# Scores of two heads at a time, on two row groups of TensorE

**Trace summary.** How to read it: one execution, slowest core, us unless ns; L and a number is a source line. 1 busy time by engine, 2 the same in 40 slices (tenths; PEclk the granted TensorE clock), 3 DMA queues, 4 the chain that set the end, 5 groups by cost and what they waited for, 6 DMA issues and landing times.

```text
span 1413.7 us, 20934 instructions
## 1 busy us (share of the span) xinstructions
PE 1383.5 (98%) x6732; PEld 633.0 (45%) x6732; DVE 976.1 (69%) x1467; ACT 1077.3 (76%) x1175; POOL 378.3 (27%) x485
## 2 busy tenths in 40 slices
PE   8899999999999999999999999999999999999997
PEld 5333353444444444444444444444444444444445
DVE  6888583667766766776776676677667667767767
ACT  2688668787787778778777877877877787787773
POOL 6211153222212212221221221222122122212207
PEclk9999999999999999999999999999999999999999
DMA  4911033111011101101101110110110111012236
GB/s 126 209 18 31 31 150 129 35 45 46 15 45 45 43 31 45 45 15 45 45 32 43 45 36 24 45 45 30 45 45 29 31 45 45 30 45 69 96 119 238
DMA packets 30451, 82.03 MB, mean 58 GB/s; under 512 B 5634, under 2 KB 10051, under 8 KB 29840
## 3 DMA queue, kind: packets, MB, share of 16 engines
q1 hardware_dynamic: 29904, 81.45, 17.7%
q0 software_dynamic: 512, 0.13, 0.1%
HBM read 61.37 MB, written 19.92 MB: 58 GB/s over the span
## 4 chain that ended last, share of the span: by engine, by line
PE 92%; DVE 3%; ACT 2%; DMA 1%; issue 1%; POOL 1%; SPq 0%; DVEq 0%; ACTq 0%; POOLq 0%
PE banks L1480 27%; PE banks L1495 27%; PE banks L1496 27%; PE banks L1415 2%; PE banks L1313 2%; PE banks L1357 2%; PE banks L1300 2%; PE banks L1428 1%; DVE nmax L1032 1%; PE banks L1461 1%; PE banks L1341 1%; PE banks L1413 1%; ACT banks L712 1%; DVE hres L1127 1%; DMA wreg<-wqkv_T 1%
## 5 line engine op out<-in xcount | busy, mean ns | idle before, releaser
L1127 DVE SCALAR_TENSOR_TENSOR hres<-banks,cur,hres 128x512 f32<-128x512 f32 x864 | 630.0, 748 | 317.5 <-PE banks L1480 316.9
L1495 PE MATMUL banks<-xT,wreg 128*128 128x512 f16 x1792 | 679.4, 379 | 2.7 <-ACT banks L712 1.5
L1496 PE MATMUL banks<-xT,wreg 128*128 128x512 f16 x1792 | 679.2, 379 | 0.0
L712 ACT ACTIVATE banks<-banks,cur 128x1024 f32<-128x1024 f32 x392 | 426.6, 1088 | 156.6 <-PE banks L1496 156.1
L1480 PE MATMUL banks<-zT,wreg 128*128 128x512 f16 x1792 | 533.6, 380 | 0.0
L715 ACT ACTIVATE banks<-banks,cur 128x1024 f32<-128x1024 f32 x392 | 426.7, 1089 | 79.5 <-PE banks L1496 79.1
L1495 PEld LDWEIGHTS banks<-xT,wreg 128*128 128x128 f16 x1792 | 175.0, 98 | 225.5 <-DVE sums L1143 9.9
L1480 PEld LDWEIGHTS banks<-zT,wreg 128*128 128x128 f16 x1792 | 175.5, 98 | 206.3
L1496 PEld LDWEIGHTS banks<-xT,wreg 128*128 128x128 f16 x1792 | 175.3, 98 | 205.0
L557 POOL CAST zT<-sums 128x512 f16<-128x512 f32 x112 | 68.5, 612 | 714.0 <-DVE sums L1143 714.0
L559 POOL TENSOR_TENSOR zT<-sums,zT 128x512 f16<-128x512 f32 x112 | 129.6, 1157 | 9.0
(11 more groups left out here) (163 smaller groups left out, 603.2 us busy)
## 6 DMA issues: line engine op xcount, KB each, us to landing
qst<-gu_q SPq DMA_DIRECT2D x56, 512.0 KB, 3.2
qst<-dn_q SPq DMA_DIRECT2D x28, 512.0 KB, 4.5
hkeep<-hres SPq DMA_DIRECT2D x16, 512.0 KB, 2.7
xT<-hkeep SPq DMA_DIRECT2D x8, 512.0 KB, 7.5
out<-xT SPq DMA_DIRECT2D x16, 256.0 KB, 2.4
qkd<-hres SPq DMA_DIRECT2D x8, 384.0 KB, 4.4
wreg<-hkeep SPq DMA_DIRECT2D x5, 512.0 KB, 8.0
out<-wreg SPq DMA_DIRECT2D x10, 256.0 KB, 2.1
```

Source lines behind the costliest of these rows:

```text
L712: act.activation(bank(0, 2), bank(0, 2), ACT.Copy, scale=cur[:, a, k:k + 1])\
L1127: dve.scalar_tensor_tensor(out=av, in0=ps, scalar=sc, in1=av, op0=ALU.mult, op1=ALU.add)\
L1495: pe.matmul(bank(2 * m + h), w, xT[:, 2 * p + h, k, 0, :], start=(k == 0), stop=False, skip_group_check=k > 0)
L1496: pe.matmul(bank(2 * m + h), w, xT[:, 2 * p + h, k, 1, :], start=False, stop=True, skip_group_check=k > 0)\
```

**Timings so far.**

| what | value |
|---|---|
| median of three runs | 1418.27 us (1414.19 to 1418.34) |
| the profiled execution: own time, span | 1415.56 us, 1413.7 us |
| TensorE busy | 1383.5 us (98%) |
| ScalarE busy | 1077.3 us (76%) |
| VectorE busy | 976.1 us (69%) |
| GpSimd busy | 378.3 us (27%) |
| granted TensorE clock, mean | 0.995 |
| chain that ended last, by engine | TensorE 92%, VectorE 3%, ScalarE 2% |
| first plain scores issued | 35.7 us |
| 82 to 164 us, busy | TensorE 78.23, ScalarE 67.34, VectorE 62.97, GpSimd 11.70 us |

**Computes.**

```python
h = _L0_tok_ref(x, A, B)                                  # 4 x 512 x 1024
h = h + _L0_attn_ref(_layernorm(h), ...)
h = h + _L0_ffn_ref(_layernorm(h), ...)                   # 1024 -> 3584 -> 1024

# in _L0_attn_ref, with H = 8 heads of E = 16 elements, HEAD_DIM = 128
qk = (x @ Wqk_w.T + Wqk_b).reshape(b, n, H, E, 2)         # q and k, b = 4, n = 512
scores = jnp.einsum('bhqd,bhkd->bhqk', q, k)
attn = jax.nn.softmax(scores, axis=-1) / HEAD_DIM ** 0.5
out = jnp.einsum('bhsl,bhlv->bhsv', attn, v)
```

**Patch.** Two heads (2p and 2p + 1, a pair) share a round of plain scores. A round is now one query tile of both heads, in two matmuls of 48 rows each: the even head's on partitions 0 to 47, the odd head's on 64 to 111. These 48 rows hold three of the six products. The transposed scores go on with all six, on 98 rows for an even head and 112 for an odd one. The rounds of a pair run in units 2p - 1 and 2p (the first pair's first two ahead of unit 0), GpSimd splits the maxima of both heads at once, and in odd units TensorE makes eight small matmuls for the rows of maxima and ScalarE copies them twice. The stacks are laid out for it: one more part is stored for each projection by itself, and a stack comes in by four loads instead of three.

```diff
-    LOADS = 2 * 3
+    LOADS = 8
+    ODD0 = 4 * E
+    MAIN = 3 * E
+    KO = ODD0 + MAIN
...
+        def round_of(u, a):
+            n = 2 * (u + 1) + a
+            return (n // TB, n % TB, n) if n < NU * 2 else None
+        def main_rows(v):
+            return slice(ODD0, KO) if v % 2 else slice(0, MAIN)
+        def max_rows(v):
+            return slice(0, E) if v % 2 else slice(KS, KM)
+        def all_rows(v):
+            return slice(0, KO) if v % 2 else slice(0, KM)
...
         def load_stack(eng, i, h0, h1, signal):
-            for r, n in ((0, 3), (3, 2), (5, 1)):
-                j = (3 - n) * x
-                eng.dma_start(dst[r * E:(r + n) * E],
-                              qkd[b, x, j:j + n].rearrange("j (e h) s -> (j e) h s", h=H)[:, h0:h1, :])\
-                    .then_inc(signal, 16)
+            src = qkd[b, x].rearrange("j (e h) s -> (j e) h s", h=H)
+            for odd in range(2):
+                hs = slice(h0 + odd, h1, 2)
+                main, rest = (ODD0, E) if odd else (0, MAIN)
+                for r, j in ((main, x), (rest, 1 - x)):
+                    eng.dma_start(dst[r:r + MAIN, odd:h1 - h0:2, :], src[j * E:(j + 3) * E, hs, :])\
+                        .then_inc(signal, 16)
...
             # GpSimd
-                if live(u, 1):
-                    pool.tensor_copy(np_[:, 0, :], m).then_inc(nparts_made, 1)
+                if live(u, 1) and u % 2:
+                    pool.wait_ge(max_made, TB * (p + 1))
+                    pool.tensor_copy(np_[:, :, 0, :], m).then_inc(nparts_made, 1)
...
             # ScalarE
-                    if k == 1 and live(u, 1):
-                        act.activation(qT[KS:KM, u - 1, :], bank(6)[KS:KM, :], ACT.Copy).then_inc(maxrow_made, 1)
+                    if k % 2 and u % 2 and live(u, 1):
+                        v = u - 1 + k // 2
+                        act.activation(qT[max_rows(v), v, :], bank(6)[max_rows(v), :], ACT.Copy)\
+                            .then_inc(maxrow_made, 1)
...
             # VectorE
+            def top(u, a):
+                    dve.wait_ge(score_ps, n + 1)
+                    dve.reduce_max(nmax[:, p % 2, :, t], bank(2 * a, 2), AX.X, negate=True).then_inc(max_made, 1)
...
             # TensorE
-                        for t in (2 * a, 2 * a + 1):
-                            x = pe.matmul(bank(t), qT[0:KS, u, t * P:(t + 1) * P], kT[0:KS, u, :],
-                                          start=True, stop=True)
+                    for j in range(2):
+                        v = 2 * p + j
+                        x = pe.matmul(bank(2 * a + j), qT[main_rows(v), v, t * P:(t + 1) * P],
+                                      kT[main_rows(v), v, :], start=True, stop=True)
...
                 if u == 0:
+                    scores(-1, 0)
+                    scores(-1, 1)
                 scores_t(0)
-                scores(0)
+                scores(u, 0)
                 scores_t(1)
-                if live(u, 1):
+                if live(u, 1) and u % 2:
                     for t in range(TB):
-                        x = pe.matmul(bank(6)[KS:KM, t * P:(t + 1) * P], nparts[:, (u - 1) % 2, :, t],
-                                      identb[:, :], start=True, stop=True)
+                        for j in range(2):
+                            rows = max_rows(j)
+                            x = pe.matmul(bank(6)[rows, t * P:(t + 1) * P],
+                                          nparts[:, u // 2 % 2, j, 0:rows.stop - rows.start, t],
+                                          identb[:, :], start=True, stop=True)
```

More of the change, by code:

```diff
@@ L84, in lm_tower_kernel @@
         mhalf = sb("mhalf", [P, NT], F32)
-        nmax = sb("nmax", [P, 2, TB], F32)
-        nparts = sb("nparts", [P, 2, 2, TB], BF16)
+        nmax = sb("nmax", [P, 2, 2, TB], F32)
+        nparts = sb("nparts", [P, 2, 2, E, TB], BF16)
         rden = sb("rden", [P, TB, HG], F32)
@@ L93, in lm_tower_kernel @@
         M = sb("M", [R, R], F32)
-        ones2 = sb("ones2", [2, S], BF16)
+        ones2 = sb("ones2", [E, S], BF16)
         sall = sb("sall", [P, 4], F32)
@@ L157, in lm_tower_kernel @@
         ds_ld = flat[0:IT, 7 * D:8 * D]
-        qkd = nc.dram_tensor("qkd", (NB, 2, 3, P, S), BF16, kind="Internal").ap()
+        qkd = nc.dram_tensor("qkd", (NB, 2, 4, P, S), BF16, kind="Internal").ap()
         hkeep = nc.dram_tensor("hkeep", (NT * P, D), F32, kind="Internal").ap()
@@ L250, in lm_tower_kernel @@
         nparts_made = sem("nparts_made")
+        nparts_zero = sem("nparts_zero")
         maxrow_ps = sem("maxrow_ps")
@@ L376, in load_stack @@
             b, x = i // 2, i % 2
-            eng.wait_ge(qk_out[i % 2], 16 * (b + 1))
+            eng.wait_ge(qk_out[i % 2], 32 * (b + 1))
             dst = (qT, kT)[x][:, b * H + h0:b * H + h1, :]
-            for r, n in ((0, 3), (3, 2), (5, 1)):
-                j = (3 - n) * x
-                eng.dma_start(dst[r * E:(r + n) * E],
-                              qkd[b, x, j:j + n].rearrange("j (e h) s -> (j e) h s", h=H)[:, h0:h1, :])\
-                    .then_inc(signal, 16)
+            src = qkd[b, x].rearrange("j (e h) s -> (j e) h s", h=H)
[5 more added lines that the diff above has]
+                        .then_inc(signal, 16)
         block = ctx.enter_context(nc.Block())
@@ L407, in _ @@
             sp.wait_ge(ones2_set, 1)
-            sp.dma_start(kT[KS:KM, :, :], ones2[:, :].unsqueeze(1).broadcast_to([2, NU, S])).then_inc(ones_in, 16)
+            for v in range(2):
+                n = (KM - KS, E)[v]
+                sp.dma_start(kT[max_rows(v), v:NU:2, :],
+                             ones2[0:n, :].unsqueeze(1).broadcast_to([n, NU // 2, S])).then_inc(ones_in, 16)
             sp.wait_ge(chain, 9)
@@ L412, in _, with store_high @@
             sp.dma_start(woT, wo_T).then_inc(wo_in, 16)
+            def store_high(i):
+                sp.wait_ge(part1_made, i + 1)
+                sp.dma_start(qkd[i // 2, i % 2, 3 * (i % 2)], term(i, 0)).then_inc(qk_out[i % 2], 16)
             def store_parts(i):
@@ L418, in store_parts @@
                     sp.wait_ge(part3_made, i - 3)
-                sp.dma_start(qkd[i // 2, i % 2].rearrange("j p s -> p j s"), part[:, i % 2, :, :])\
+                x = i % 2
+                sp.dma_start(qkd[i // 2, x, 1 - x:4 - x].rearrange("j p s -> p j s"), part[:, x, :, :])\
                     .then_inc(qk_out[i % 2], 16)
+            store_high(0)
+            store_high(1)
             store_parts(0)
@@ L426, in _ @@
                     load_stack(sp, i, h0, h1, signal)
+            store_high(2)
+            store_high(3)
             store_parts(2)
@@ L431, in _ @@
             for b in range(2, NB):
+                for i in range(2 * b, 2 * b + 2):
+                    store_high(i)
                 for i in range(2 * b, 2 * b + 2):
@@ L519, in _ @@
             gather(13, NT)
+            pool.memset(nparts[:, :, :, 2:E, :], 0.0).then_inc(nparts_zero, 1)
             rstd1(2)
             def head_slot(u):
-                if live(u, 1):
[L524 to L527, removed]
-                    pool.tensor_copy(np_[:, 0, :], m).then_inc(nparts_made, 1)
-                    pool.wait_ge(nparts_made, 2 * u - 1)
-                    pool.tensor_tensor(np_[:, 1, :], m, np_[:, 0, :], ALU.subtract).then_inc(nparts_made, 1)
+                if live(u, 1) and u % 2:
+                    p = u // 2
+                    m, np_ = nmax[:, p % 2], nparts[:, p % 2]
+                    pool.wait_ge(max_made, TB * (p + 1))
+                    if p >= 2:
+                        pool.wait_ge(maxrow_ps, p - 1)
+                    pool.tensor_copy(np_[:, :, 0, :], m).then_inc(nparts_made, 1)
+                    pool.wait_ge(nparts_made, 2 * p + 1)
+                    pool.tensor_tensor(np_[:, :, 1, :], m, np_[:, :, 0, :], ALU.subtract).then_inc(nparts_made, 1)
                 if u == 1:
@@ L642, in high @@
                 if i >= 2:
-                    act.wait_ge(qk_out[i % 2], 16 * (i // 2))
+                    act.wait_ge(qk_out[i % 2], 32 * (i // 2))
                 act.activation(term(i, 0), bank(k), ACT.Copy).then_inc(part1_made, 1)
@@ L675, in head_slot @@
                 if u == 2:
-                    act.wait_ge(ones_in, 16)
+                    act.wait_ge(ones_in, 32)
                 elif u == 3:
@@ L687, in head_slot @@
                         act.activation(exps(u - 2)[:, k, :], bank(4 + k % 2), ACT.Exp).then_inc(ex_made, 1)
-                    if k == 1 and live(u, 1):
-                        act.wait_ge(maxrow_ps, u)
-                        act.activation(qT[KS:KM, u - 1, :], bank(6)[KS:KM, :], ACT.Copy).then_inc(maxrow_made, 1)
+                    if k % 2 and u % 2 and live(u, 1):
+                        v = u - 1 + k // 2
+                        act.wait_ge(maxrow_ps, u // 2 + 1)
+                        act.activation(qT[max_rows(v), v, :], bank(6)[max_rows(v), :], ACT.Copy)\
+                            .then_inc(maxrow_made, 1)
```

(74 more changed lines are left out.)

**Predicted.** TensorE was taken to set the 3.25 us unit, with ScalarE then limiting it to 2.97; 0.28 us over some 26 units gives 7.3 us, adjusted for start costs and overlap to 7 us, so 1411 us, 8 in 10 between 1402 and 1420.

**Effect.** Run time stayed within half a per cent, up by 0.40%.

The changed kernel takes 1423.44 us (median of 15 runs, 1417.11 to 1425.39) against 1417.01 us for the kernel before in the same comparison: a ratio of 1.0040, 95% interval 1.0030 to 1.0049. It is slower by some 6 us.

The account below looks back on a forecast made before the run.

Parts of the forecast that it names:

- That matmuls of two row groups run at once: In each round of plain scores, the two 48-row matmuls run at once in their row groups, so a round costs half.
- That a unit so loses 0.43 us of TensorE's work: Per unit, two rounds of 0.43 us on TensorE (0.86 us) are halved, so 0.43 us goes.
- That ScalarE lets a unit fall to 2.97 us: ScalarE's four exponentials and one copy, not reduced, limit a unit to about 2.97 us from 3.25, 0.28 us less.
- That two more reductions at the start, two more loads and VectorE's side work cost some 1 us together: Start and side-work units: 1 us taken off; the reductions, at most 2.44 us, mostly hidden by keep-warm matmuls.
- That VectorE's side work leaves less to gain: Units in which VectorE has side work count against the gain, within the 1 us taken off.
- The way to the other side, 1421 us: Row groups run serially, saving nothing; odd units' extra work, 2.44 us fill and waits add; slower by over 0.3%: 0.15.

**Why the prediction was wrong.**

Forecast was 1411 us, 6 to 7 us less than before, with 1402 to 1420 as the range; the change measured 1.0040 of the time before, 1423.44 us for 1417.01. The main cause of the loss is the start of the attention. In the profiled executions the changed kernel is 9.4 us behind at unit 10 (90.50 us for 81.06), 0.7 us of which it is behind at its first scores, and it gains back 1.4 us from there to the last unit. In those first units TensorE's granted clock is 0.78 on average from 36 to 82 us, with 16 us at 1.2 GHz, where the kernel before has 1.00. With eleven matmuls put into TensorE's waits at the start and nothing else changed, the clock there was 0.96 and the median 1419.99 us, 1.0025 of the time before in place of 1.0040: about half of the loss was gone by the medians, two fifths by the ratios. At unit 10 that kernel was still 3.96 us late, counted from the first scores. Of these, 2.0 us were there at the first transposed score, behind the opening rounds and the matmuls between them; most of the rest arose in units 4 and 5, in a longer wait for ScalarE (2.02 us for 0.60) and a short fall of the clock.

- **That matmuls of two row groups run at once: right.** Four of 48 rows are done in 0.61 us, where four of 96 rows took 1.03 and four of 48 rows on a single row group 1.02.
- **That a unit so loses 0.43 us of TensorE's work: wrong, and the first step that failed.** The prediction halved the 0.43 us of a round and took the neighbours as unchanged. Each change between a 48-row and a 98-row matmul bares a weight load, 0.10 us, and a round between transposed scores has two. A transposed score and a round take 0.64 us for 0.66: 0.04 us saved in a unit, not 0.43. With scores cut to 48 rows in the kernel before, and no pairs, eight units took 30.30 us for 27.35, which is the price of the changes alone. With the pairs kept but all six products in the scores again, so that the two heads run one after the other, they took 27.61, as good as the 27.55 of the changed kernel.
- **That ScalarE lets a unit fall to 2.97 us: wrong too.** Its own work is below that, 5.69 us for two units without a hole, but it also waits 0.78 us for a transposed score that stands behind the multiplication by v in TensorE's order; two units take 6.47 us, where two took 6.50 before. The kernel before had the same wait, 0.45 and 0.35 us in two units. The prediction added up busy times and did not follow the chain from a freed bank over TensorE back to ScalarE. Putting a unit's two rounds next to each other, which halves the changes of row shape, brought nothing (27.72 us for eight units). Cutting the multiplication by v in halves on top of that, one of them ahead of the third transposed score, brought them to 26.15 us and the kernel to 1414.54 us. The Trainium skill's page "TensorEngine Tiling (Array Packing)", under PSUM Bottleneck, says that tiling speeds up TensorE and not what empties PSUM, the banks that matmuls write to. The trace agrees on that (an exponential took 0.596 us before and 0.593 after), but what held a unit here was TensorE's order, not the length of ScalarE's work.
- **That two more reductions at the start, two more loads and VectorE's side work cost some 1 us together: wrong, and the largest error.** The reductions (2.44 us) were taken to hide behind the keep-warm matmuls (which only keep TensorE busy), but these stand ahead of the first scores and not behind them. TensorE waits 1.11 and 0.74 us for the maxima of the two opening rounds, the units behind them start later, and the clock falls, for which the sum had no term. With the waits filled, unit 10 still came 3.96 us later than before, counted from the first scores (49.33 us for 45.37); in the trace of the changed kernel it came 4.75 us later still, with the clock at 0.78. Waits for the loads are not seen there.
- **That VectorE's side work leaves less to gain: the other way round.** The 1.4 us that are gained after unit 10 lie between units 10 and 22, where that work stands (42.56 us for 43.96). GpSimd splits the maxima half as often, and TensorE's weight loads wait for it less: 3.2 us from 82 to 164 us, where it was 11.4 before (its matmuls 0.3 and 1.3). That this is what brings the 1.4 us is not shown.
- **The way to the other side, 1421 us, was priced well and reasoned wrongly.** It had the row groups running one after the other. They overlap, the gain was lost at the changes of row shape and behind TensorE's order, and only the late start held. That 1421 lies near the measured 1423.44 is luck in the main: the fall of the clock was not in it.

What takes the clock down is settled in part. A wait of 2 us put into the kernel before gave a fall of some microseconds and 1.6 us of time. Matmuls of 48 rows, without any added wait, gave 1.2 GHz for most of 38 to 110 us. The changed kernel has both, and taking away either one (waits filled, or all six products) shortens the fall without ending it; so does putting a unit's two rounds next to each other, which takes away neither. How much of the loss belongs to the clock and how much to the opening rounds is open as well, and the runs pull both ways. With the pairs and all six products the mean clock was 0.992, nearly the 0.993 of the kernel before, and the kernel was still 4.4 us slower (1421.43 us for 1417.01). But of the 15 runs of the changed kernel the one with the highest mean clock, 0.993, took 1417.11 us, as long as the kernel before, and those at 0.986 to 0.989 took 1419.55 to 1425.39.

**What to carry to other kernels.**

Count the changes of row shape when you put small matmuls on row groups: here a pair saved 0.22 us and two changes gave 0.20 of it back. Several pairs next to each other pay for fewer changes, but with two of them together the units here went no faster, so the order that holds the other engines should be looked at first. Where an in-order engine feeds another through two banks, follow the chain from freed bank to next use rather than compare busy sums; the longest instruction in that order is the one to cut or move. And before you put dependent rounds at the start of a stage, look at what TensorE does meanwhile: a late start is paid once, a fallen clock for as long as it lasts.

**What the runs showed of the hardware.**

- Two matmuls of 48 rows on two row groups run at once: four of 512 columns took 0.61 us, and 1.02 us where all stood on one row group.
- A change between 48-row and 98-row matmuls cost 0.10 us on TensorE, with the weight load starting with the matmul and not ahead of it; between 96 and 98 rows it cost nothing (0.22 us from one to the next).
- A stretch in which TensorE was busy throughout ran at 1.2 GHz. With 48-row scores in the kernel before, TensorE was busy for all of 84 to 110 us and the granted clock was 0.50; with the same units it was 1.00 from 110 to 164 us.
